# Moving the second pair of scores of the next batch to other places in a fused attention kernel

## The chip, the cores and the metric

The kernel runs on one core of one Trainium2 chip. The metric is the device time of one execution in microseconds (us). It is taken from runs of the whole program, and a profile of one execution stands beside it. Both versions compute the same values from the same instructions; only the order of some of them on three engines differs.

## The reference

The kernel is one gated block of a Flamingo model: cross attention from a context onto the text, then a feed-forward net with spiking neurons. Cut to what matters here:

```
# x (8, 224, 512), ctx (8, 750, 512), 8 heads of 64
ln  = layernorm(normed x)                                    # the 224 latents of a batch
q   = ln @ Wq
kv  = concat([layernorm(ctx), ln]) @ Wkv                     # 974 keys and values of a batch
sim = einsum('bhid,bhjd->bhij', q * 8, k)
sim = sim - max(sim, axis=-1)
out = einsum('bhij,bhjd->bhid', softmax(sim), v) @ Wout
x   = x + tanh(g_xattn) * out
x   = x + tanh(g_ffn) * spiking_ffn(layernorm(x))
```

The product of two fp32 matrices is made from three passes: each operand is split into a high part and a low part (suffixes `hi` and `lo` in the code), and high*high, low*high and high*low are added up.

## The kernel before, in words

Work runs over 8 batches. The 974 keys of a batch lie in 8 tiles of at most 128 rows. The 8 heads are taken as 4 pairs (p = 0 to 3), and each pair's scores are made in two halves of 4 key tiles each: `scores(b, p, 0)` fills the four score banks in PSUM with steps k = 0 and 1, and `scores(b, p, 1)` fills the same banks again with steps 2 and 3. Each engine has its own program, written out by hand in the order in which it runs; engines meet only at semaphores. One turn of the loop over batches finishes batch b and already starts batch b+1: its keys and queries, the scores of its pairs 0 and 1, and its values 0 to 3. The stretch at the end of a turn, from `attend(b, 3)` to the end of `batch`, is called the tail here. There are seven tails: one in a first turn written out by itself, six in the loop. The eighth batch has its own program without a tail.

What each engine does in a tail:

- PE (the matmul engine) makes `attend(b, 3)` (probabilities times values, 32 matmuls), `values(b+1, t)` (12 matmuls a tile), `max_transposes` and `max_rows` (small transposes on the way to the row maxima), `totals(b, 3)` (the softmax denominators) and the two halves of `scores(b+1, 1, ...)` (24 matmuls each).
- ACT copies scores from PSUM to `probs` (`copy_scores`, two copies a step), copies values from PSUM to `vals` (`copy_values`), takes exponentials, and makes the high part of each finished pair of heads (`heads_hi`).
- DVE folds the copied score steps into running maxima (`folds`, one for each step 1 to 3, two instructions each), turns these into row maxima (`maxima`, `query_maxima`, `row_maxima`), subtracts them (`subtract`, one for each head), divides the attended heads by their totals (`normalise`: a reciprocal and a multiplication) and makes the low part (`heads_lo`).
- POOL sums the probabilities of a pair over the key tiles (`denominators`).

The waits that the rest speaks of: `values(b, t)` for t = 2 to 5 takes the bank of the value tile two before it and so waits for that tile's copy; `heads_hi(b, p)` on ACT waits until `normalise(b, p)` is done on DVE; `copy_scores(b+1, 1, 0)` waits for `attend(b, 3)` and for the sums of `denominators(b, 3)`, since it overwrites those probabilities; the second half of a pair's scores waits for the copies of step 0 and the fold of step 1; and the first half waits for the folds of steps 2 and 3 of the pair before. In the code:

```
values, L584:      pe.wait_ge(v_done, b * VF + (t - 1))
heads_hi, L1182:   act.wait_ge(on_done, b * PAIRS + (p + 1))
copy_scores, L1092: act.wait_ge(dsum_done, b * PAIRS + (p - 1))
```

The next turn begins on PE with `values(b, 4)`, where b is now the new batch. On ACT it begins with `variances` and `copy_values(b, 3)`; in the eighth batch's own program it begins on PE with `out_projection(b - 1, ...)`, which waits for the copy of value tile 2 as well.

Of the kernel before, what the change touches and what calls it, by code (L numbers as in the profile page):

```python
# [51 lines left out]
def flamingo_block(nc, x, ctx_in, g_xattn, g_ffn, Wq, Wkv, Wout, gm, bm, gl, bl, WfcT, WprojT, out):  # L52
# [51 lines left out]
    with keep:  # L104
# [418 lines left out]
        def _(pe):  # L523
# [53 lines left out]
            def values(b, t, after_out=False, first=False):  # L577

                if t < 2:
                    pe.wait_ge(kq_done, (4, 8)[t] if first else b * 12 + (7 + t))  # L580
                elif t < 6:
                    if after_out:
                        pe.wait_ge(x1_done[t - 4], b + 1)
                    pe.wait_ge(v_done, b * VF + (t - 1))  # L584
                elif t == 6:
                    pe.wait_ge(v_done, b * VF + 6)
                else:
                    pe.wait_ge(kq_done, b * 12 + 9)
                product(value_bank(t)[0:ROWS[t], :], lambda i, k: xT[:, i, k, XS + AT[t]:XS + AT[t] + ROWS[t]],
                        lambda i, k: wv[:, i, k, :], DC).then_inc(v_mm, 1)  # L590

            def scores(b, p, half, first=False, last=False):

                s = p % 2
                pe.wait_ge(kq_done, b * 12 + (3 * p + 3))
                n = b * PAIRS + p
                for k in (2 * half, 2 * half + 1):
                    if k >= 2:
                        pe.wait_ge(*((s_copied, n * COPIES + 2) if k == 2 else (top_done, n * FOLDS + 2)))
                    elif p == 3 and last:  # L600
                        pe.wait_ge(z_lo, 2 * k + 2)
                    elif p == 3:
                        pe.wait_ge(xlo_done, b * 2 * DC + (3 * DC + 2 * k + 2))
                    elif first:
                        pe.wait_ge(xlo_done, DC + 2 * k + 2)
                    else:
                        pe.wait_ge(top_done, n * FOLDS - (2 if k == 0 else 0))
                    for t in (2 * k, 2 * k + 1):
                        for n_, (i, j) in enumerate(PASSES):
                            for e in range(2):  # L610
                                rows = slice(e * DH, (e + 1) * DH)
                                mm = pe.matmul(score[0:ROWS[t], 2 * (k % 2) + e, t % 2 * L:(t % 2 + 1) * L],  # L612
                                               kst[rows, s, i, AT[t]:AT[t] + ROWS[t]], qst[rows, s, j, :],
                                               start=(n_ == 0), stop=(n_ == 2))
                    mm.then_inc(s_mm, 1)
# [11 lines left out]
            def attend(b, p, bank=heads_out):  # L627

                pe.wait_ge(v_done, b * VF + VF)
                if bank is heads_out:  # L630
                    pe.wait_ge(on_done, b * PAIRS + p)
                pe.wait_ge(exp_done, b * HEADS + (2 * p + 2))
                for t in range(TILES):
                    if t >= VF:
                        pe.wait_ge(v_lat, b * VL + (t - VF + 1))
                    for e in range(2):
                        h = 2 * p + e
                        mm = pe.matmul(bank[e * DH:(e + 1) * DH, 0:L], vals[0:ROWS[t], t, h * DH:(h + 1) * DH],  # L638
                                       probs[0:ROWS[t], h % 4, t * L:(t + 1) * L],
                                       start=(t == 0), stop=(t == TILES - 1))  # L640
                mm.then_inc(pv_mm, 1)
# [92 lines left out]
            def batch(b, first=False):  # L734
                values(b, 4)
                values(b, 5)
                keys_queries(b, 2, (2,))
                max_transposes(b, 1)
                values(b, 6)
                max_rows(b, 1)  # L740
                values(b, 7)
                attend(b, 0)
                totals(b, 0)
                scores(b, 2, 0)
                keys_queries(b, 3, (0,))
                scores(b, 2, 1)
                keys_queries(b, 3, (1, 2))
                if first:
                    first_turn(b)
                else:  # L750
                    turn(b)
                keys_queries(b + 1, 0, (2,))
                keys_queries(b + 1, 1, (0,))
                keys_queries(b + 1, 1, (1,))
                max_transposes(b, 3)
                keys_queries(b + 1, 1, (2,))
                max_rows(b, 3)
                attend(b, 2)
                totals(b, 2)
                scores(b + 1, 0, 0)  # L760
                keys_queries(b + 1, 2, (0, 1))
                scores(b + 1, 0, 1)
                attend(b, 3)
                values(b + 1, 0)
                values(b + 1, 1)
                max_transposes(b + 1, 0)
                totals(b, 3)
                scores(b + 1, 1, 0)
                max_rows(b + 1, 0)
                values(b + 1, 2)  # L770
                values(b + 1, 3)
                scores(b + 1, 1, 1)

            def last_batch(b):
                out_projection(b - 1, 0, 1, behind=(v_done, b * VF + 3))
# [311 lines left out]
        def _(act):  # L1087
            def copy_scores(b, p, *steps, first=False):

                if not first and steps[0] == 0:  # L1090
                    act.wait_ge(pv_mm, b * PAIRS + (p - 1))
                    act.wait_ge(dsum_done, b * PAIRS + (p - 1))  # L1092
                for k in steps:
                    act.wait_ge(s_mm, (b * PAIRS + p) * STEPS_S + (k + 1))
                    r = ROWS[2 * k]
                    for e in range(2):
                        act.activation(probs[0:r, (2 * p + e) % 4, 2 * k * L:(2 * k + 2) * L],  # L1097
                                       score[0:r, 2 * (k % 2) + e, 0:2 * L], ACT.Copy).then_inc(s_copied, 1)
# [58 lines left out]
            def copy_values(b, *ts):  # L1157

                act.wait_ge(pv_mm, b * PAIRS)
                for t in ts:  # L1160
                    act.wait_ge(v_mm, b * TILES + (t + 1))
                    act.activation(vals[0:ROWS[t], t, :], value_bank(t)[0:ROWS[t], :], ACT.Copy).then_inc(v_done, 1)
# [178 lines left out]
            def batch(b, first=False):  # L1341
                if first:
                    first_turn(b)
                else:
                    turn(b)
                heads_hi(b, 1)
                kq_hi_parts(b + 1, 1, 0, 1, 2)
                copy_scores(b + 1, 0, 0, 1)
                exponentials(b, 6)
                exponentials(b, 7)  # L1350
                copy_scores(b + 1, 0, 2)
                kq_hi_parts(b + 1, 2, 0)
                heads_hi(b, 2)
                copy_scores(b + 1, 0, 3)
                kq_hi_parts(b + 1, 2, 1)
                copy_values(b + 1, 0, 1)
                copy_scores(b + 1, 1, 0, 1)
                heads_hi(b, 3)
                copy_values(b + 1, 2)
                exponentials(b + 1, 0)  # L1360
                copy_scores(b + 1, 1, 2, 3)

            def split_hi(i, w, *ks):
                for k in ks:
# [124 lines left out]
        def _(dve):  # L1489
# [294 lines left out]
            def batch(b, first=False, ahead=True):  # L1784
                if first:
                    first_turn(b)
                else:
                    turn(b)
                folds(b, 3, 2)
                kq_lo_parts(b + 1, 0, 2)  # L1790
                folds(b, 3, 3)
                maxima(b, 3)
                kq_lo_parts(b + 1, 1, 0)
                heads_lo(b, 1)
                query_maxima(b, 3)
                kq_lo_parts(b + 1, 1, 1, 2)
                subtract(b, 6)
                subtract(b, 7)
                folds(b + 1, 0, 1)
                normalise(b, 2)  # L1800
                if ahead:
                    statistics(b + 2, 0)
                folds(b + 1, 0, 2)
                kq_lo_parts(b + 1, 2, 0)
                heads_lo(b, 2)
                kq_lo_parts(b + 1, 2, 1)
                folds(b + 1, 0, 3)
                maxima(b + 1, 0)
                if ahead:
                    statistics(b + 2, 1)  # L1810
                query_maxima(b + 1, 0)
                normalise(b, 3)
                subtract(b + 1, 0)
                folds(b + 1, 1, 1)
                heads_lo(b, 3)
                subtract(b + 1, 1)
                folds(b + 1, 1, 2, 3)

            def split_lo(i, w, *ks):
                for k in ks:  # L1820
# [316 lines left out]
```

## Time and profile before

| | before |
|---|---|
| time, median of 3 runs | 1039.9 us (1039.87 to 1040.29) |
| span of the profiled execution, first to last instruction | 1037.8 us |
| PE busy | 1024.2 us (99%) |
| DVE busy | 714.2 us (69%) |
| ACT busy | 576.7 us (56%) |
| POOL busy | 312.1 us (30%) |

The span counts from the first to the last instruction of the profiled execution, and the device time also holds what lies around it; for the profiled execution only the span is listed. The difference between the median and the span is 2.1 us. A busy engine is one that executes instructions; waits on semaphores are not counted. A share is a mean over the whole program, which has an attention part (about the first 690 us, eight batches of about 87 us) and a feed-forward part.

### The profile page before, as it was taken

The page shows a single profiled execution, that of the slowest core. Times are in us where ns is not written, and L with a number is a line of the kernel's source. Part 1 is how long each engine was busy: PE and PEld are TensorE (multiplying, and loading weights), DVE is VectorE, ACT ScalarE, POOL GpSimd, SP SyncE. Part 2 cuts the span into 40 slices and gives each one's busy share as a digit, 9 for nine tenths or more (in the row PEclk, how much of TensorE's full clock was granted, in tenths as well). Part 3 has the DMA queues.
Part 4 walks back from the last instruction along what each step waited for, and adds up shares of the span by engine and source line. Part 5 has one row for each costly group of instructions (what it writes and reads, how often), then busy time and mean ns, then how long its engine had stood idle before and what let it go on. Part 6 is the DMA issues. An engine that isn't in the chain of part 4 may idle for free.

```text
span 1037.8 us, 18632 instructions
## 1 busy us (share of the span) xinstructions
PE 1024.2 (99%) x6919; PEld 841.8 (81%) x6919; DVE 714.2 (69%) x1155; ACT 576.7 (56%) x1117; POOL 312.1 (30%) x289
## 2 busy tenths in 40 slices
PE   6999999999999999999999999999999999999998
PEld 5878778878877887887887788777788888998888
DVE  6589978887896897888789687879434223343342
ACT  6668476566457647656645764466446423455520
POOL 5444543445335344334533535334000000000000
PEclk9999999999999999999999999999999999999999
DMA  6402001200300300120030020132430000200111
GB/s 199 137 1 78 2 1 43 72 1 0 112 0 0 112 1 0 37 75 0 0 112 0 0 76 0 36 92 59 153 122 21 1 1 21 102 1 21 41 61 42
DMA packets 32231, 47.53 MB, mean 46 GB/s; under 512 B 2617, under 2 KB 11849, under 8 KB 32185
## 3 DMA queue, kind: packets, MB, share of 16 engines
q1 hardware_dynamic: 32132, 46.87, 14.3%
q8 instruction: 30, 0.49, 0.2%
q14 instruction: 16, 0.13, 0.0%
q10 hardware_dynamic: 53, 0.04, 0.0%
HBM read 39.56 MB, written 7.34 MB: 45 GB/s over the span
## 4 chain that ended last, share of the span: by engine, by line
PE 95%; DVE 3%; DMA 1%; issue 1%; ACT 0%; SPq 0%; DVEq 0%; ACTq 0%
PE work L529 40%; PE work L688 14%; PE score L701 14%; PE heads_out L638 10%; PE score L612 9%; PE score L544 2%; PE heads_out L650 1%; PE score L958 1%; PE work L855 1%; DVE top L1500 1%; DMA vals<-in_L_xattn_Wkv 1%; DVE on L1584 1%; PE maxes L625 1%; DVE probs L1536 1%; PE heads_out L529 0%
## 5 line engine op out<-in xcount | busy, mean ns | idle before, releaser
L2015 POOL TENSOR_TENSOR dsum<-dsum,probs 128x448 f32<-128x448 f32 (+1 forms) x186 | 220.5, 1186 | 14.6
L529 PE MATMUL work<-wv,xT 128*128 128x512 f32 (+2 forms) x768 | 186.5, 397 | 0.5 <-DVE kst L1549 0.5
L529 PEld LDWEIGHTS work<-wv,xT 128*128 128x128 f32 (+2 forms) x768 | 137.4, 183 | 36.9 <-issue 2.3
L529 PE MATMUL work<-xT,wk 128*128 128x512 f32 (+3 forms) x708 | 167.2, 388 | 0.0
L688 PE MATMUL work<-zT,wf 128*128 128x512 f32 (+1 forms) x768 | 164.0, 364 | 0.0
L1097 ACT ACTIVATE probs<-score 128x448 f32<-128x448 f32 (+2 forms) x256 | 119.3, 548 | 75.5 <-PE score L612 75.5
L688 PEld LDWEIGHTS work<-zT,wf 128*128 128x128 f32 x768 | 131.5, 189 | 22.9 <-issue 0.7
L529 PEld LDWEIGHTS work<-xT,wk 128*128 128x128 f32 x708 | 129.4, 188 | 24.2 <-DVE qst L1554 0.5
L1536 DVE TENSOR_TENSOR probs<-probs,maxes 128x1792 f32<-128x1792 f32 x64 | 128.4, 2016 | 1.1
L2012 POOL TENSOR_TENSOR dsum<-probs 128x448 f32<-128x448 f32 x31 | 35.8, 1155 | 277.7 <-ACT probs L1103 277.7
L701 PE MATMUL score<-hT,wp 128*128 128x512 f32 (+1 forms) x576 | 117.4, 354 | 0.0
L1675 DVE TENSOR_TENSOR hT<-h,hT 128x512 fp32r<-128x512 f32 (+1 forms) x48 | 29.2, 607 | 123.8 <-ACT hT L1232 123.7
L2020 POOL TENSOR_TENSOR rstd<-ve,halfneg 128x4 f32<-128x4 f32 (+1 forms) x22 | 25.3, 1148 | 284.5 <-ACT ve L1203 201.5
L701 PEld LDWEIGHTS score<-hT,wp 128*128 128x128 f32 x576 | 96.0, 189 | 14.9
L612 PEld LDWEIGHTS score<-qst,kst 64*128 64x128 f32 (+2 forms) x1536 | 87.7, 181 | 21.2 <-issue 21.0
L1220 ACT ACTIVATE relu<-work 128x512 f32<-128x512 f32 (+1 forms) x64 | 34.8, 543 | 123.0 <-PE work L688 122.8
L638 PE MATMUL heads_out<-probs,vals 128*64 128x224 f32 (+1 forms) x992 | 100.8, 355 | 0.0
L1102 ACT ACTIVATE probs<-probs 128x1344 f32<-128x1344 f32 x64 | 85.6, 1338 | 27.1 <-DVE probs L1536 26.7
L612 PE MATMUL score<-qst,kst 64*128 64x224 f32 (+2 forms) x1536 | 99.8, 275 | 0.0
L638 PEld LDWEIGHTS heads_out<-probs,vals 128*64 128x64 f32 (+1 forms) x992 | 68.2, 136 | 26.7 <-issue 5.5
L1500 DVE TENSOR_TENSOR top<-score,top 112x448 f32<-112x448 f32 (+1 forms) x128 | 72.1, 617 | 16.5 <-ACT probs L1097 16.1
L1549 DVE SCALAR_TENSOR_TENSOR kst<-work,shift,kst 128x224 fp32r<-128x224 f32 (+4 forms) x93 | 48.6, 550 | 25.7 <-ACT kst L1129 14.5
(209 smaller groups left out, 1344.2 us busy)
## 6 DMA issues: line engine op xcount, KB each, us to landing
xin<-in_ctx SPq DMA_DIRECT2D x28, 256.0 KB, 3.9
neuron<-in_L_ffn_W_fc SPq DMA_DIRECT2D x16, 256.0 KB, 3.1
neuron<-in_L_ffn_W_proj SPq DMA_DIRECT2D x16, 256.0 KB, 2.8
xin<-in_ctx SPq DMA_DIRECT2D x14, 238.0 KB
xin<-in_x SPq DMA_DIRECT2D x14, 224.0 KB, 7.5
zt<-x_scratch SPq DMA_DIRECT2D x3, 1024.0 KB, 5.9
fin<-x_scratch SPq DMA_DIRECT2D x3, 1024.0 KB, 5.7
out<-fin SPq DMA_DIRECT2D x10, 256.0 KB, 2.0
```

The lines of the kernel that those rows point to most:

```text
L529: mm = pe.matmul(bank, lhs(i, k), rhs(j, k), start=(n == 0), stop=(n == len(passes) * chunks - 1))
L612: mm = pe.matmul(score[0:ROWS[t], 2 * (k % 2) + e, t % 2 * L:(t % 2 + 1) * L], kst[rows, s, i, AT[t]:AT[t] + ROWS[t]], qst[rows, s, j, :], ...
L638: mm = pe.matmul(bank[e * DH:(e + 1) * DH, 0:L], vals[0:ROWS[t], t, h * DH:(h + 1) * DH], probs[0:ROWS[t], h % 4, t * L:(t + 1) * L], star ...
L688: mm = pe.matmul(up_bank(j)[:, 0:n], wf[:, w, j, k * P:(k + 1) * P], zT[:, a_, k, 0:n], start=(m == 0 and k == 0), stop=(m == len(PASSES) ...
L701: mm = pe.matmul(score[:, d, 0:n], wp[:, w, j, d * P:(d + 1) * P], h_part(g, j, a_)[:, 0:n], start=(j == 0 and m == 0), stop=(j == FC - 1 ...
L1097: act.activation(probs[0:r, (2 * p + e) % 4, 2 * k * L:(2 * k + 2) * L], score[0:r, 2 * (k % 2) + e, 0:2 * L], ACT.Copy).then_inc(s_copied, 1)
L1102: act.activation(probs[:, h % 4, 0:CTX_TILES * L], probs[:, h % 4, 0:CTX_TILES * L], ACT.Exp)
L1500: dve.tensor_tensor(top[0:r, e, :], score[0:r, 2 * (k % 2) + e, 0:2 * L], other, ALU.max).then_inc(top_done, 1)
L1536: dve.tensor_tensor(v, v, row.to_broadcast([P, TILES, L]), ALU.subtract).then_inc(sub_done, 1)
L1549: ins = dve.scalar_tensor_tensor(kst[:, s, 1, lo:hi], bank[:, lo - at:hi - at], shift[:, 0, c, v:v + 1], kst[:, s, 0, lo:hi].bitcast(F32), ...
L2012: pool.tensor_tensor(total, tile(0), tile(1), ALU.add).then_inc(dchain, 1)
L2015: pool.tensor_tensor(total[0:ROWS[t]], total[0:ROWS[t]], tile(t), ALU.add).then_inc(dchain if t < TILES - 1 else dsum_done, 1)
```

## The change: where the two halves of the next batch's second pair of scores stand

On PE the first half, `scores(b+1, 1, 0)`, moves from behind `totals(b, 3)` to directly behind `attend(b, 3)`. The second half, `scores(b+1, 1, 1)`, moves from the end of the turn, behind values 2 and 3, to directly behind `totals(b, 3)`. The programs of ACT and DVE are put in an order that goes with it. Nothing is added or taken away.

```
 # PE, batch
                 attend(b, 3)
+                scores(b + 1, 1, 0)
                 values(b + 1, 0)
                 values(b + 1, 1)
                 max_transposes(b + 1, 0)
                 totals(b, 3)
-                scores(b + 1, 1, 0)
+                scores(b + 1, 1, 1)
                 max_rows(b + 1, 0)
                 values(b + 1, 2)
                 values(b + 1, 3)
-                scores(b + 1, 1, 1)
 # ACT, batch
-                copy_scores(b + 1, 0, 2)
+                copy_scores(b + 1, 0, 2, 3)
                 kq_hi_parts(b + 1, 2, 0)
                 heads_hi(b, 2)
-                copy_scores(b + 1, 0, 3)
                 kq_hi_parts(b + 1, 2, 1)
+                copy_scores(b + 1, 1, 0, 1)
                 copy_values(b + 1, 0, 1)
-                copy_scores(b + 1, 1, 0, 1)
+                copy_scores(b + 1, 1, 2, 3)
                 heads_hi(b, 3)
                 copy_values(b + 1, 2)
                 exponentials(b + 1, 0)
-                copy_scores(b + 1, 1, 2, 3)
 # DVE, batch
-                folds(b + 1, 0, 2)
+                folds(b + 1, 0, 2, 3)
                 kq_lo_parts(b + 1, 2, 0)
                 heads_lo(b, 2)
                 kq_lo_parts(b + 1, 2, 1)
-                folds(b + 1, 0, 3)
                 maxima(b + 1, 0)
                 if ahead:
                     statistics(b + 2, 1)
+                folds(b + 1, 1, 1)
                 query_maxima(b + 1, 0)
+                folds(b + 1, 1, 2, 3)
+                subtract(b + 1, 0)
                 normalise(b, 3)
-                subtract(b + 1, 0)
-                folds(b + 1, 1, 1)
                 heads_lo(b, 3)
                 subtract(b + 1, 1)
-                folds(b + 1, 1, 2, 3)
```

What the instructions of ACT's tail are, before, in the first turn (the loop's turns have the same order; `vals<-work` is a copy of values, `oT<-on` the high part of the heads, `probs<-score` a copy of scores, `probs<-probs` an exponential):

```order
L1162 ACTIVATE vals<-work 128x512 x2
L1097 ACTIVATE probs<-score 128x448 x4
L1184 ACTIVATE oT<-on,shift 128x224
L1162 ACTIVATE vals<-work 128x512
L1102 ACTIVATE probs<-probs 128x1344
L1103 ACTIVATE probs<-probs 112x448
L1097 ACTIVATE probs<-score 119x448 x2
L1097 ACTIVATE probs<-score 112x448 x2
```

And now:

```order
L1097 ACTIVATE probs<-score 128x448 x4
L1162 ACTIVATE vals<-work 128x512 x2
L1097 ACTIVATE probs<-score 119x448 x2
L1097 ACTIVATE probs<-score 112x448 x2
L1184 ACTIVATE oT<-on,shift 128x224
L1162 ACTIVATE vals<-work 128x512
L1102 ACTIVATE probs<-probs 128x1344
L1103 ACTIVATE probs<-probs 112x448
```

The four copies of the second half moved from the end of the tail to a place ahead of the heads' high part and of the third copy of values.

The same place on DVE, before, from the end of the statistics to the end of the tail (`on<-heads_out` with the reciprocal ahead of it is `normalise(b, 3)`, `maxes<-maxes` and `probs<-probs,maxes` are `subtract`, `top<-score` are folds):

```order
L1519 TENSOR_REDUCE qmax<-maxes 14x128
L1584 RECIPROCAL on<-heads_out 128x224
L1586 TENSOR_TENSOR on<-heads_out,on 128x224
L1526 STREAM_TRANSPOSE maxes<-maxes 128x448
L1536 TENSOR_TENSOR probs<-probs,maxes 128x1792
L1500 TENSOR_TENSOR top<-score,probs 128x448 x2
L1591 SCALAR_TENSOR_TENSOR oT<-on,shift,oT 128x224
L1536 TENSOR_TENSOR probs<-probs,maxes 128x1792
L1500 TENSOR_TENSOR top<-score,top 119x448 x2
L1500 TENSOR_TENSOR top<-score,top 112x448 x2
```

And now (line numbers of DVE are one smaller in the changed file):

```order
L1499 TENSOR_TENSOR top<-score,probs 128x448 x2
L1518 TENSOR_REDUCE qmax<-maxes 14x128
L1499 TENSOR_TENSOR top<-score,top 119x448 x2
L1499 TENSOR_TENSOR top<-score,top 112x448 x2
L1525 STREAM_TRANSPOSE maxes<-maxes 128x448
L1535 TENSOR_TENSOR probs<-probs,maxes 128x1792
L1583 RECIPROCAL on<-heads_out 128x224
L1585 TENSOR_TENSOR on<-heads_out,on 128x224
L1590 SCALAR_TENSOR_TENSOR oT<-on,shift,oT 128x224
L1535 TENSOR_TENSOR probs<-probs,maxes 128x1792
```

All the folds of the second pair and the first subtraction moved ahead of the division by the totals, which was the second entry and is now the seventh.

## Rows read from the trace of the kernel before

**Rows 1.** Profile page: span, and busy time of each engine.

```profile
span 1037.8 us, 18632 instructions
PE 1024.2 (99%) x6919; PEld 841.8 (81%) x6919; DVE 714.2 (69%) x1155; ACT 576.7 (56%) x1117; POOL 312.1 (30%) x289
```

**Rows 2.** Timeline of PE, third tail: start, length, engine, line, operation, count.

```profile
294.00 3.25 PE L638 MATMUL heads_out<-probs,vals 128*64 128x224 f32 x32
297.18 5.75 PE L529 MATMUL work<-wv,xT 128*128 128x512 f32 x24
...
302.97 0.60 PE L650 MATMUL heads_out<-dsum,ones 128*64 128x224 f32 x4
303.50 1.60 PE L612 MATMUL score<-qst,kst 64*128 64x224 f32 x24
305.03 0.39 PE L625 MATMUL maxes<-ident,qmax 128*128 128x14 f32 x2
305.27 5.69 PE L529 MATMUL work<-wv,xT 128*128 128x512 f32 x24
310.90 1.52 PE L612 MATMUL score<-qst,kst 64*119 64x224 f32 x24
312.35 5.84 PE L529 MATMUL work<-wv,xT 128*119 128x512 f32 x24
318.03 1.50 PE L529 MATMUL work<-xT,wq 128*128 128x226 f32 x12
```

**Rows 3.** Timeline of DVE, same tail; in brackets: idle before it, and releaser.

```profile
294.60 1.16 DVE L1500 TENSOR_TENSOR top<-score,top 119x448 f32<-119x448 f32 x2 [0.29 <-ACT probs L1097]
...
303.76 0.65 DVE L1519 TENSOR_REDUCE qmax<-maxes 14x128 f32<-14x512 f32 x1
304.33 1.53 DVE L1584 RECIPROCAL on<-heads_out 128x224 f32<-128x224 f32 x1
305.90 0.39 DVE L1586 TENSOR_TENSOR on<-heads_out,on 128x224 f32<-128x224 f32 x1
306.21 0.66 DVE L1526 STREAM_TRANSPOSE maxes<-maxes 128x448 f32<-128x448 f32 x1
306.90 2.02 DVE L1536 TENSOR_TENSOR probs<-probs,maxes 128x1792 f32<-128x1792 f32 x1
308.84 1.15 DVE L1500 TENSOR_TENSOR top<-score,probs 128x448 f32<-128x448 f32 x2
...
312.94 2.22 DVE L1500 TENSOR_TENSOR top<-score,top 119x448 f32<-119x448 f32 x4 [0.66 <-ACT probs L1097]
315.19 0.62 DVE L1508 TENSOR_TENSOR top<-top 128x448 f32<-128x448 f32 x1
```

**Rows 4.** Timeline of POOL, same tail: the denominators of the batch's last pair.

```profile
293.04 7.62 POOL L2015 TENSOR_TENSOR dsum<-dsum,probs 128x448 f32<-128x448 f32 x6
```

**Rows 5.** Timeline of ACT, same tail.

```profile
306.33 0.48 ACT L1184 ACTIVATE oT<-on,shift 128x224 fp32r<-128x224 f32 x1
308.28 0.60 ACT L1162 ACTIVATE vals<-work 128x512 f32<-128x512 f32 x1 [1.47 <-PE work L529]
308.95 1.33 ACT L1102 ACTIVATE probs<-probs 128x1344 f32<-128x1344 f32 x1
310.19 0.56 ACT L1103 ACTIVATE probs<-probs 112x448 f32<-112x448 f32 x1
311.83 1.85 ACT L1097 ACTIVATE probs<-score 119x448 f32<-119x448 f32 x4 [1.08 <-PE score L612]
313.54 0.23 ACT L1138 ACTIVATE nmu<-mv 128x4 f32<-128x4 f32 x1
...
314.29 0.61 ACT L1162 ACTIVATE vals<-work 128x512 f32<-128x512 f32 x1
```

**Rows 6.** Stretches: each engine's busy time, granted clock (PEclk), DMA share, GB/s.

```profile
0.00:5.00 5.00, 0.00 (x0) 0.00 (x0) 1.40 (x11) 1.49 (x2) 4.10 (x10) 1.00 0.56 195
5.00:10.00 5.00, 2.97 (x14) 2.96 (x15) 3.49 (x15) 2.13 (x5) 3.23 (x7) 1.00 0.89 284
```

More of the change, by code:

```diff
@@ L763, in batch @@
                 attend(b, 3)
+                scores(b + 1, 1, 0)
                 values(b + 1, 0)
@@ L767, in batch @@
                 totals(b, 3)
-                scores(b + 1, 1, 0)
+                scores(b + 1, 1, 1)
                 max_rows(b + 1, 0)
@@ L771, in batch @@
                 values(b + 1, 3)
-                scores(b + 1, 1, 1)
             def last_batch(b):
@@ L1350, in batch @@
                 exponentials(b, 7)
-                copy_scores(b + 1, 0, 2)
+                copy_scores(b + 1, 0, 2, 3)
                 kq_hi_parts(b + 1, 2, 0)
                 heads_hi(b, 2)
-                copy_scores(b + 1, 0, 3)
                 kq_hi_parts(b + 1, 2, 1)
+                copy_scores(b + 1, 1, 0, 1)
                 copy_values(b + 1, 0, 1)
-                copy_scores(b + 1, 1, 0, 1)
+                copy_scores(b + 1, 1, 2, 3)
                 heads_hi(b, 3)
@@ L1360, in batch @@
                 exponentials(b + 1, 0)
-                copy_scores(b + 1, 1, 2, 3)
             def split_hi(i, w, *ks):
@@ L1802, in batch @@
                     statistics(b + 2, 0)
-                folds(b + 1, 0, 2)
+                folds(b + 1, 0, 2, 3)
                 kq_lo_parts(b + 1, 2, 0)
@@ L1806, in batch @@
                 kq_lo_parts(b + 1, 2, 1)
-                folds(b + 1, 0, 3)
                 maxima(b + 1, 0)
@@ L1810, in batch @@
                     statistics(b + 2, 1)
+                folds(b + 1, 1, 1)
                 query_maxima(b + 1, 0)
+                folds(b + 1, 1, 2, 3)
+                subtract(b + 1, 0)
                 normalise(b, 3)
-                subtract(b + 1, 0)
-                folds(b + 1, 1, 1)
                 heads_lo(b, 3)
                 subtract(b + 1, 1)
-                folds(b + 1, 1, 2, 3)
             def split_lo(i, w, *ks):
```

## The prediction, made before the changed kernel had run

> **What bounds the kernel now.** I read the page first: PE is busy for 1024.2 of 1037.8 us, and the next engine, DVE, for 714.2 [rows 1]. So the reader should ask one question of every edit: does it give PE less to do, or does it make PE wait? The timelines of the four engines over one tail answer it. PE's rows of the third tail follow each other without an idle gap from the attention of the last pair at 294.00 to the next batch's queries at 318.03 [rows 2]. The other six tails show the same order at the same distances, so one stands for seven. Nothing waits there that the change could shorten. The same matmuls run in another order, so a gain can only come from the seams between them, and a loss from every wait that the new order makes PE meet.
>
> **PE's new order, if nothing waits.** I write it on the clock of the third tail. The first half takes 303.50 to 305.03 = 1.53 us, the second 310.90 to 312.35 = 1.45 us [rows 2]. Directly behind attend the first half runs from 297.18 to 298.71; values 0 and 1, the transpose and the totals each start 1.53 later than now, the totals at 304.50; the second half runs from 304.50 + 0.53 = 305.03 to 306.48; `max_rows` takes 0.24; values 2 and 3 start at 306.72 and take 5.63 as now, so `values(b+1, 4)` of the next turn starts at 312.35, exactly where it starts today [rows 2]. The order alone is worth nothing.
>
> **The waits of the first half.** It needs the folds of steps 2 and 3 of the pair before. DVE starts the first of these at 294.60, and four folds in a row take 312.94 to 315.19 = 2.25 us, so both are through at 296.85, before PE arrives at 297.18 [rows 2, 3]. The first half waits for nothing, with 0.3 us to spare, and more for its second step. The pair-0 parts that the folds overtake on DVE are done before value tile 0 is due, which is now 1.5 us later.
>
> **The waits of the second half.** Its step 2 needs the copies of step 0, which wait for POOL's sums: 293.04 + 7.62 = 300.66 [rows 4]. Four copies take about 1.85 [rows 5], so they end at about 302.6, well before 305.03. The copies of values 0 and 1 queued behind them end by about 303.1 and 305.1, before values 2 and 3 ask for them at 306.7 and 309.5. Its step 3 needs the fold of step 1, which DVE takes up where it now makes `query_maxima`, at 303.76 [rows 3], and ends 1.1 later, at about 304.9; PE asks for it at about 305.8. `query_maxima` follows by 305.5, and `max_rows` asks at 306.48. No wait here either, with 0.9 us to spare.
>
> **The wait that appears.** On ACT the copy of value tile 2 stands behind `heads_hi(b, 3)`, as before. Before, that costs nothing: the division it waits for ends at 305.90 + 0.39 = 306.29, `heads_hi` runs at 306.33, and the copy at 308.28, as soon as PE has made the tile [rows 3, 5]. Now DVE takes the division only behind the folds of the second half and the first subtraction, and both engines work in the order written. So I follow the chain from PE's second half:
>
> - second half starts 305.03; its first copy 0.93 later (310.90 to 311.83 now) [rows 2, 5]: 305.96
> - first fold of it 1.11 later (311.83 to 312.94) [rows 3, 5]: 307.07
> - four folds, 2.25: 309.32 [rows 3]
> - `row_maxima` 306.21 to 306.90 = 0.69, subtraction 306.90 to 308.84 = 1.94 [rows 3]: 311.95
> - reciprocal 304.33 to 305.90 = 1.57, multiplication 0.39 [rows 3]: 313.91
> - ACT starts 0.03 after DVE's end (subtraction ends 308.92, exponential starts 308.95 [rows 3, 5]); `heads_hi` lasts 0.48, and the next instruction starts about 0.09 before such an end, as 308.95 + 1.33 against 310.19 shows [rows 5]: 314.33
> - copy of values 0.60 [rows 5], and about 0.05, my estimate from the 0.03 above, until PE moves: 314.98
>
> `values(b+1, 4)` needs this copy, because it overwrites a bank used by tile 2, and PE stands ready at 312.35. It waits 314.98 - 312.35 = 2.63 us. Put otherwise: the chain from the start of the second half is 9.95 us long, and PE has 1.45 + 0.24 + 5.63 = 7.32 us of work to cover it.
>
> **What is late next.** Behind that copy ACT has an exponential (1.24 to its second part, then 0.56, of which the next starts about 0.1 early: 1.7), `variances` (313.54 to 314.29 = 0.75) and the copy of value 3 [rows 5]. It ends at 314.33 + 0.50 + 1.70 + 0.75 + 0.60 = 317.88, and PE wants it for values 5 after half of the 5.68 us that values 4 and 5 take [rows 2], at 314.98 + 2.84 = 317.82: with 0.05 for the signal another 0.1 us. The copy of value 4 stands one exponential later, at 317.8 + 1.7 + 0.6 = 320.1, and PE asks for it after values 5, at 317.92 + 2.84 = 320.76: in time. The rest of the turn has waits on PE everywhere, so the late engines are back in step, and all start the next tail as they would have. The eighth batch starts with the output projection, which needs the same copy: 2.63 again, without the 0.1.
>
> **The sum.** Seven tails of 2.63 = 18.4, six turns of 0.1 = 0.6: 19.0 us. PE is the bound to the end, so nothing gives them back: the span goes from 1037.8 to 1056.8. The 2.1 us between span and median I leave as they are: 1039.9 + 19.0 = 1058.9 us.
>
> **The rivals.** About 0.2%, 2 us, is what a measurement of this kernel can tell from no change.
>
> *No change, 1039.9 us:* the copy is there when PE asks. For this the chain of 9.95 would have to fit in 7.32. Its terms are lengths measured side by side, and the largest, folds, subtraction and division, lie on one engine that has to do them one by one. Against it is also that in the trace ACT is empty for 1.47 us ahead of that copy and does not start the exponential behind it early [rows 5]. 3 in 100.
>
> *Faster:* the place is the seams. The same kind of half takes 1.53 in one place and 1.45 in another [rows 2]. If each of five changed seams in a tail gave 0.1, that would be 0.5 x 7 = 3.5 us, 1036.4. It decides only if the wait of 2.63 is not there at all, and then from 0.3 us a tail. 2 in 100.
>
> *More waits, about 1064 to 1073 us:* the second half is itself late, because DVE comes to the fold of step 1 later than at 303.76 or the copies of step 0 start later. Beyond the 0.9 us to spare each microsecond moves the whole chain and costs 7 us; 1 to 2 us more give 1066 to 1073. For it speaks that DVE is the busier of the two, against it that every step up to there is only exchanged with its neighbours. 5 in 100.
>
> *A slower clock, about 1079 us:* PE has no gap of this size in the tails today; a gap of 2.6 us in each could cost clock as well. The granted clock stands at 1.00, the 2.4 GHz level, in a stretch of 5 us in which PE does nothing and in the next, in which it starts [rows 6], which speaks against it. If the clock did fall to the 1.2 GHz level for the length of one value product, 2.84 us [rows 2] would become 5.68, 20 us in seven tails: 1058.9 + 20 = 1079. 4 in 100. The Trainium skill, "TensorE: Matmul & The Clock Gate", section "HAM oscillation — how this bites in real kernels", warns of this: a loop in which PE idles for long enough each time runs its next matmuls at half clock, every time. By that rule the time would be the 1079; by the row it is 1058.9.
>
> **How the numbers follow.** My forecast has 86 in 100. Its own range: the terms could each be off by some 0.1 us, and how ACT and DVE overlap at the two hand-overs by 0.3, together 0.7 a tail, 5 us: 1054 to 1064. That leaves out about 14 in 100 by the rivals and a little of its own, so it is also my range, with the low end a little lower, at 1053, since a wait that PE partly hides behind loading weights would shorten it. Slower has 86 + 5 + 4 = 95 in 100, faster 2, no change 3.
>
> **What would show it.** In the changed profile the first `work<-wv,xT` of a turn stands behind an idle gap of 2.6 us on PE, put down to ACT's copy of values; that copy stands behind `heads_hi`, and `heads_hi` has idled about 6 us for the multiplication on DVE. No gap ahead of either half of the scores, and one of about 0.1 us ahead of values 5. PE's busy time stays at 1024. I am wrong if the gap is not at values 4, or if a gap stands ahead of the second half.

## The result: 1061.3 us, 2.0% slower

| | before | changed |
|---|---|---|
| time, median of 5 runs each | 1039.87 us (1038.48 to 1040.29) | 1061.27 us (1057.99 to 1062.81) |
| ratio to before, 95% interval | | 1.0203 [1.0191, 1.0214] |
| span of the profiled execution | 1037.8 us | 1060.9 us |
| PE busy | 1024.2 us | 1029.4 us |

Two things stand out: the time went up by 21.4 us, and its spread went from 1.8 to 4.8 us. Both come from one gap on PE, as the rest shows. On the page of the changed kernel [rows 1 for before] the span and the engines read:

```profile
span 1060.9 us, 18626 instructions
PE 1029.4 (97%) x6919; PEld 844.3 (80%) x6919; DVE 714.6 (67%) x1155; ACT 575.2 (54%) x1117; POOL 311.2 (29%) x289
```

The span is 23.1 us longer, and PE is busy for 5.2 us more, with the same number of matmuls. PE's timeline of the third tail (start, length, engine, line, operation, count; in brackets the idle time ahead of it and what ended it) answers to [rows 2]:

```profile
300.02 3.25 PE L638 MATMUL heads_out<-probs,vals 128*64 128x224 f32 x32
303.20 1.60 PE L612 MATMUL score<-qst,kst 64*128 64x224 f32 x24
304.73 5.75 PE L529 MATMUL work<-wv,xT 128*128 128x512 f32 x24
310.32 0.27 PE L620 MATMUL maxes<-ident,rmax 128*14 128x128 f32 x1
310.52 0.60 PE L650 MATMUL heads_out<-dsum,ones 128*64 128x224 f32 x4
311.05 1.50 PE L612 MATMUL score<-qst,kst 64*119 64x224 f32 x24
312.48 0.39 PE L625 MATMUL maxes<-ident,qmax 128*128 128x14 f32 x2
312.72 5.73 PE L529 MATMUL work<-wv,xT 128*128 128x512 f32 x24
320.88 7.39 PE L529 MATMUL work<-wv,xT 128*119 128x512 f32 x24 [2.43 <-ACT vals L1162]
```

Neither half of the scores waits. One gap stands in the tail, 2.43 us ahead of values 4, ended by ACT's copy of values. And values 4 and 5, which took 5.84 us before [rows 2], take 7.39. DVE, from the fold of step 1 on, shows why the copy is late; it answers to [rows 3]:

```profile
309.75 1.12 DVE L1499 TENSOR_TENSOR top<-score,probs 128x448 f32<-128x448 f32 x2
310.79 0.67 DVE L1518 TENSOR_REDUCE qmax<-maxes 14x128 f32<-14x512 f32 x1
313.09 2.22 DVE L1499 TENSOR_TENSOR top<-score,top 119x448 f32<-119x448 f32 x4 [1.63 <-ACT probs L1097]
315.22 0.65 DVE L1525 STREAM_TRANSPOSE maxes<-maxes 128x448 f32<-128x448 f32 x1
315.91 2.02 DVE L1535 TENSOR_TENSOR probs<-probs,maxes 128x1792 f32<-128x1792 f32 x1
317.85 1.55 DVE L1583 RECIPROCAL on<-heads_out 128x224 f32<-128x224 f32 x1
319.43 0.39 DVE L1585 TENSOR_TENSOR on<-heads_out,on 128x224 f32<-128x224 f32 x1
```

The totals that the reciprocal needs were there at about 311; it runs at 317.85, behind the folds and the subtraction. ACT, same tail [rows 5 for before]:

```profile
311.98 1.85 ACT L1097 ACTIVATE probs<-score 119x448 f32<-119x448 f32 x4 [0.86 <-PE score L612]
319.86 0.48 ACT L1184 ACTIVATE oT<-on,shift 128x224 fp32r<-128x224 f32 x1 [6.03 <-DVE on L1585]
320.25 0.58 ACT L1162 ACTIVATE vals<-work 128x512 f32<-128x512 f32 x1
```

ACT stands for 6.03 us at `heads_hi`, and the copy of value tile 2, whose matmuls ended near 315.5, has to wait behind it. PE starts 0.05 us after the copy ends (320.25 + 0.58 = 320.83 against 320.88).

The longer matmuls are the clock. These are stretches of the same tail: the length, the busy time (and count) of PE, of its weight loads, of DVE, ACT and POOL, then the granted clock as a share of the full 2.4 GHz level, the DMA share and GB/s:

```profile
320.00:321.00 1.00, 0.12 (x1) 0.12 (x2) 0.62 (x2) 1.00 (x3) 0.00 (x0) 1.00 0.00 0
321.00:322.00 1.00, 1.00 (x5) 0.79 (x6) 1.00 (x1) 1.00 (x2) 0.00 (x0) 1.00 0.00 0
322.00:323.00 1.00, 1.00 (x5) 0.73 (x4) 1.00 (x2) 1.00 (x7) 0.13 (x1) 0.65 0.00 0
323.00:324.00 1.00, 1.00 (x4) 0.78 (x3) 0.96 (x2) 1.00 (x4) 1.00 (x1) 0.50 0.00 0
324.00:325.00 1.00, 1.00 (x4) 0.67 (x4) 0.62 (x1) 1.00 (x2) 0.92 (x3) 0.50 0.00 0
325.00:326.00 1.00, 1.00 (x4) 0.79 (x3) 0.00 (x0) 1.00 (x3) 0.92 (x3) 0.64 0.00 0
```

The clock is at 1.00 through the gap and falls to 0.50, the 1.2 GHz level, about 1.4 us after PE has gone back to work (at 322.3, from the 0.65 of its stretch); it is back at 1.00 from 326 on. This does not happen behind every gap. All seven, on PE's timeline:

```profile
141.02 7.40 PE L529 MATMUL work<-wv,xT 128*119 128x512 f32 x24 [2.33 <-ACT vals L1162]
...
231.69 5.97 PE L529 MATMUL work<-wv,xT 128*119 128x512 f32 x24 [2.43 <-ACT vals L1162]
...
320.88 7.39 PE L529 MATMUL work<-wv,xT 128*119 128x512 f32 x24 [2.43 <-ACT vals L1162]
...
411.46 7.18 PE L529 MATMUL work<-wv,xT 128*119 128x512 f32 x24 [2.43 <-ACT vals L1162]
...
501.93 7.40 PE L529 MATMUL work<-wv,xT 128*119 128x512 f32 x24 [2.43 <-ACT vals L1162]
...
592.61 5.96 PE L529 MATMUL work<-wv,xT 128*119 128x512 f32 x24 [2.43 <-ACT vals L1162]
...
681.81 5.77 PE L529 MATMUL work<-wo,oT 128*128 128x512 f32 x24 [2.42 <-DVE oT L1590]
```

Read the second column: four of seven have the slow clock (7.2 to 7.4 us), three do not. The seventh row belongs to the eighth batch, which starts with the output projection. That waits for the heads' low part on DVE (L1590) too, and here this and the copy of value tile 2 both end at 681.67 (681.22 + 0.45 and 681.09 + 0.58), both behind the late division. From one gap to the next it is 89.2 us where the clock held (231.69 to 320.88) and 90.47 to 90.68 where it fell, so a fall costs about 1.4 us. The sum: gaps 16.9, four falls 5.6, and six turns in which the way from one gap to the next is 0.16 longer than the old turn of 86.61 us plus the gap, 1.0; that is 23.5, and the first tail came 0.4 us earlier than before in this execution. Together the 23.1 us of the span.

### The profile page after: what moved, and what is told of

Same layout as the page of the kernel before. It is cut to its first block, busy times and chain, and to the rows that moved or that the text cites. A ratio compares the mean times of both kernels' runs of the same rounds, so it can differ in the third digit from the quotient of the medians.

```text
span 1060.9 us, 18626 instructions
## 1 busy us (share of the span) xinstructions
PE 1029.4 (97%) x6919; PEld 844.3 (80%) x6919; DVE 714.6 (67%) x1155; ACT 575.2 (54%) x1117; POOL 311.2 (29%) x289
## 4 chain that ended last, share of the span: by engine, by line
PE 89%; DVE 6%; issue 3%; ACT 1%; DMA 1%; ACTq 0%; DVEq 0%
PE work L529 36%; PE work L688 14%; PE score L701 13%; PE heads_out L638 9%; PE score L612 8%; PE score L544 2%; DVE top L1499 2%; DVE on L1583 2%; PE heads_out L650 1%; PE score L958 1%; PE work L855 1%; DMA vectors<-in_L_xattn_bl 1%; DVE probs L1535 1%; ACT probs L1097 1%; DVE maxes L1525 1%
## 5 line engine op out<-in xcount | busy, mean ns | idle before, releaser
L529 PE MATMUL work<-wv,xT 128*128 128x512 f32 (+2 forms) x768 | 193.0, 407 | 14.9 <-ACT vals L1162 14.5
L529 PEld LDWEIGHTS work<-wv,xT 128*128 128x128 f32 (+2 forms) x768 | 141.5, 188 | 53.9 <-ACT vals L1162 17.6
```

The lines of the kernel that those rows point to most:

```text
L529: mm = pe.matmul(bank, lhs(i, k), rhs(j, k), start=(n == 0), stop=(n == len(passes) * chunks - 1))
```

## The experiments

My theory behind the result: the copy of value tile 2 is late because the division of the last pair stands behind the folds and the subtraction on DVE, and `heads_hi`, which waits for it, stands ahead of that copy on ACT. On top of the gap, PE loses clock behind it in some tails. The rivals: the new order of PE itself, or the load of four copies in a row on ACT, make the gap; and the clock falls for some other reason.

**The division early.** In the changed kernel, on DVE:

```
                 query_maxima(b + 1, 0)
+                normalise(b, 3)
                 folds(b + 1, 1, 2, 3)
                 subtract(b + 1, 0)
-                normalise(b, 3)
                 heads_lo(b, 3)
```

> The changed kernel with one part undone: DVE makes the division of the last pair behind the query maxima, ahead of the folds of steps 2 and 3 and of the subtraction. My theory (the copy of value tile 2 is late only because the division stands behind 4.9 us of folds, row maxima and subtraction): the idle gap of 2.4 us ahead of values 4 is gone in all seven tails, and with it the falls of the granted clock; a wait of up to 0.1 us at values 5 may stay, because the subtraction ends a little later. Time 1039.9 to 1041.5 us. Rival (the second half's four copies on ACT, or PE's new order itself, make the gap): the gap stays and the time is 1058 to 1062 us.

Measured: 1040.19 us (10 runs, 1038.85 to 1040.91) against 1039.26 of before (19 runs), ratio 1.0008 [0.9999, 1.0018], granted clock 1.000 in the profiled execution and 0.998 to 1.000 over the runs. On PE, in the third tail, the gap is gone, and values 2 to 5 run as one stretch:

```profile
303.94 1.50 PE L612 MATMUL score<-qst,kst 64*119 64x224 f32 x24
305.37 0.39 PE L625 MATMUL maxes<-ident,qmax 128*128 128x14 f32 x2
305.61 11.53 PE L529 MATMUL work<-wv,xT 128*128 128x512 f32 x48
316.98 1.50 PE L529 MATMUL work<-xT,wq 128*128 128x226 f32 x12
```

ACT takes the heads' high part straight behind the copies, and the copy of tile 2 as soon as PE has made the tile:

```profile
304.87 1.84 ACT L1097 ACTIVATE probs<-score 119x448 f32<-119x448 f32 x4 [0.86 <-PE score L612]
306.58 0.51 ACT L1184 ACTIVATE oT<-on,shift 128x224 fp32r<-128x224 f32 x1
308.66 0.60 ACT L1162 ACTIVATE vals<-work 128x512 f32<-128x512 f32 x1 [1.58 <-PE work L529]
```

One pair of instructions in another place takes the 21 us away to within 1 us, and PE's new order and the four copies in a row are still there. So neither of these makes the gap by itself. The new order gains nothing either.

**The copy ahead of the heads.** In the changed kernel, on ACT:

```
                 copy_scores(b + 1, 1, 2, 3)
-                heads_hi(b, 3)
                 copy_values(b + 1, 2)
+                heads_hi(b, 3)
                 exponentials(b + 1, 0)
```

> The changed kernel with ACT copying value tile 2 ahead of the heads' high part, and the high part ahead of the first exponential. My theory of queues worked in order: values 4 waits no more, but the exponential, the variances and the copy of value tile 3 now stand behind the late division, so the copy of tile 3 ends about 2.2 us after PE asks for it: the gap moves from values 4 to values 5 (in the eighth batch to the second part of the output projection, 1.4 us). Time about 1055 us plus 1.5 us for each tail in which the clock falls, 1054 to 1061 us. Rival (only the copy of tile 2 is on the way, whatever stands behind it has room): no gap, 1039.9 to 1041 us.

Measured: 1055.78 us (4 runs, 1053.75 to 1059.64), ratio 1.0153 [1.0136, 1.017], granted clock 0.995 to 0.999. On PE, two of the seven gaps, and the last one, in the eighth batch:

```profile
144.16 4.38 PE L529 MATMUL work<-wv,xT 128*119 128x512 f32 x12 [2.04 <-ACT vals L1162]
...
234.47 3.06 PE L529 MATMUL work<-wv,xT 128*119 128x512 f32 x12 [2.13 <-ACT vals L1162]
...
677.02 7.38 PE L529 MATMUL work<-wo,oT 128*128 128x512 f32 x24 [2.33 <-DVE oT L1590]
```

In the first six the stretch behind the gap now has 12 matmuls: it is values 5, and values 4 did not wait. So the gap has moved one product on, as the queue has it: ACT's exponential, variances and copy of tile 3 stand behind the division as the copy of tile 2 did. Only at the eighth batch was I off: there the first part of the output projection waits for the heads' low part on DVE as well, and the gap is 2.33 us, not 1.4. In this profiled execution the clock fell behind three of the seven gaps: the first (4.38 us for 12 matmuls), the sixth (4.54) and the seventh (7.38 for 24).

**First half alone.** Only the first half of the scores moves; the second goes back behind values 3, and DVE takes the division ahead of the subtraction again:

```
 # PE
                 attend(b, 3)
                 scores(b + 1, 1, 0)
                 values(b + 1, 0)
+                max_transposes(b + 1, 0)
                 values(b + 1, 1)
-                max_transposes(b + 1, 0)
                 totals(b, 3)
-                scores(b + 1, 1, 1)
                 max_rows(b + 1, 0)
                 values(b + 1, 2)
                 values(b + 1, 3)
+                scores(b + 1, 1, 1)
 # DVE
-                folds(b + 1, 1, 1)
                 query_maxima(b + 1, 0)
-                folds(b + 1, 1, 2, 3)
+                normalise(b, 3)
                 subtract(b + 1, 0)
-                normalise(b, 3)
+                folds(b + 1, 1, 1)
                 heads_lo(b, 3)
                 subtract(b + 1, 1)
+                folds(b + 1, 1, 2, 3)
```

On ACT the copies of steps 2 and 3 go back behind the first exponential.

> Only the first half of the scores moves to directly behind attend (with the transpose of the maxima one value tile earlier, so that the row maxima have cover); the second half stays behind values 2 and 3, and the division stands ahead of the subtraction as in the kernel before. Theory (PE has no idle time in a tail and its work does not change): no gap, 1039.9 plus or minus 1 us. Rival (the seam between attend and the first half, or the folds that it needs early, cost or give something): a change of 0.1 to 1 us a tail, 1033 to 1047 us, and a gap ahead of the first half if it is the folds.

Measured: 1039.95 us (10 runs), ratio 1.0008 [0.9998, 1.0017]; PE shows no idle time in any tail. The place directly behind attend costs nothing and gives nothing that these runs can tell from zero.

**The gap filled.** Behind values 3 on PE, in the changed kernel:

```
                 values(b + 1, 3)
+                pe.wait_ge(top_done, (b + 1) * PAIRS * FOLDS + 2 * FOLDS)
+                for i in range(21):
+                    pe.transpose(score[:, i % 4, 0:P], ident[:, :], ident[:, :])
```

The transposes write into the score banks, so they first wait until the second pair's folds are done.

> The changed kernel with 21 small transposes (2.2 us of work whose result nobody reads) on PE between values 3 and values 4, where it idles for 2.4 us. Theory (the falls of the granted clock behind the gap come from PE having idled in it): the wait for the copy stays, so values 4 start as late as in the changed kernel, but the clock is 1.000 in every tail; values 4 and 5 always take about 5.9 us. Time about 1039.9 + 7 x 2.43 = 1057 us in every run, with a spread under 1 us where the changed kernel had 4.8. Rival (the falls have another cause): 1058 to 1063 us with falls in one to four tails, as in the changed kernel.

Measured: 1056.82 us (4 runs, 1056.54 to 1057.72), ratio 1.0173 [1.0156, 1.019], granted clock 1.000 in each of the four. The spread is 1.2 us, a little more than the 1 us that I expected. The third tail on PE:

```profile
316.03 2.46 PE L775 MATMUL score<-ident 128*128 128x128 f32 x21
318.61 5.96 PE L529 MATMUL work<-wv,xT 128*119 128x512 f32 x24
```

Work of no use in the gap makes the kernel faster. It stands 1056.82 - 1039.26 = 17.6 us above the before that was measured beside it, the changed kernel 21.4 above its own: 3.8 us less, and the two intervals of the ratio do not touch. Values 4 start as late as ever (8.15 us after values 2 here, 310.46 to 318.61, and 8.16 in the changed kernel), but at the full clock. This splits the result in two: 17.6 us are the wait, 2.5 a tail, and what the changed kernel has beyond that is clock.

**The gap half filled, and a longer gap.** The first has 10 transposes instead of 21. The second is the changed kernel with the division one subtraction later:

```
                 subtract(b + 1, 0)
-                normalise(b, 3)
-                heads_lo(b, 3)
                 subtract(b + 1, 1)
+                normalise(b, 3)
+                heads_lo(b, 3)
```

> The changed kernel with 10 instead of 21 small transposes of no use between values 3 and values 4: PE works for the first 1.1 us of the gap and idles for the last 1.3 us. Values 4 still start as late, so without a fall of the clock the time is that of the filled gap, 1056.8 us. Theory (it is the idle time that costs clock, so less of it costs less): no fall or at most one in a run, 1056.5 to 1058.5 us. Rival (any idle gap ahead of the values products, however short, does it): one to four falls of 1.4 us as in the changed kernel, 1058 to 1063 us.

> The changed kernel with the division of the last pair one subtraction (1.94 us) later still on DVE. Theory: the gap ahead of values 4 grows by that 1.94 us to about 4.4 us idle in each of the seven tails, 1039.3 + 7 x 4.5 = 1071 us without falls of the clock, and the clock falls in more of the tails than the one to four of the changed kernel, five to seven at 1.4 to 2 us each: 1078 to 1085 us. Rival (falls hit a tail by chance, whatever the length of the gap): one to four falls, 1072 to 1077 us. Rival to the chain (the division is not what the copy waits for): the gap stays at 2.4 us, 1058 to 1063 us.

Measured, half filled: 1057.24 us (4 runs, 1056.73 to 1057.46) against 1039.90 of before (7 runs), ratio 1.0165 [1.0148, 1.0182], clock 0.999 to 1.000. A row of PE's timeline, third tail:

```profile
319.59 5.96 PE L529 MATMUL work<-wv,xT 128*119 128x512 f32 x24 [1.33 <-ACT vals L1165]
```

Measured, longer gap: 1083.21 us (4 runs, 1082.04 to 1083.93) against the same 1039.90, ratio 1.0412 [1.0395, 1.0429], clock 0.984 to 0.986. PE's timeline, second and third tail:

```profile
236.97 7.40 PE L529 MATMUL work<-wv,xT 128*119 128x512 f32 x24 [4.36 <-ACT vals L1162]
...
329.52 7.41 PE L529 MATMUL work<-wv,xT 128*119 128x512 f32 x24 [4.36 <-ACT vals L1162]
```

The gap grew from 2.43 to 4.36, by 1.93, the one subtraction of 1.94 us that I had put ahead: the chain runs through the division. In the profiled executions the clock fell behind none of seven gaps of 1.3 us (values 4 and 5 took 5.96 or 5.97 us each time), three of seven of 2.0 to 2.3 us (the copy ahead of the heads), four of seven of 2.4 us, and all seven of 4.4 us (7.2 to 8.7 us). The mean clocks of the other runs go the same way: 0.999 to 1.000 with the short gap, 0.984 to 0.986 with the long one. The rival that falls come by chance, whatever the length of the gap, is out. Why equal gaps differ stays open.

None of the seven new versions beats the kernel before. In that kernel PE works without a gap through its tails, and none of the seven gives it less to do; the two that have no gap either, the division early and the first half alone, are level with it.

## Why the prediction was right, and where it missed

- *No gap at either half of the scores:* so it was, in all seven tails. The copies behind the sums of POOL, the folds of the pair before and the fold of step 1 were all in time.
- *The gap ahead of values 4, seven times, from the late division:* shown. The place and the chain were as written, and taking the division out of the chain takes the gap away, in all seven places. In the eighth batch the prediction named only the copy; the output projection waits for the heads' low part as well, which ended at the same time, so that the 2.4 us there came out right partly by luck. The seams that might have made it faster gave nothing.
- *Its size, 2.63 us:* idle were 2.43, and the wait costs 2.5 a tail by the filled gap. The term that I mis-sized is "four folds, 2.25". In the row it came from, the next instruction waits for the last fold before it starts; in the chain the next one is a transpose that does not use the fold's result, and four folds took 313.09 to 315.22 = 2.13. The rest of the difference is that idle time counts from the modelled end of the last matmul, 312.72 + 5.73, which is 0.1 us after the point at which the next would have started.
- *0.1 us at values 5:* values 4 and 5 took 5.96 where the clock held, 5.84 before: 0.12. The stretch shows no idle time of its own for it, but in the second tail the copy of tile 3 ended at 234.55 (233.97 + 0.58) and values 5 started at 234.61, as close behind it as values 4 behind theirs. That fits a short wait for this copy; no run took the copy away to show it.
- *The sum, 19.0 us at full clock:* 17.6 by the filled gap. *PE's busy time, to stay at 1024:* it is 1029.4, and the slower clock is what it grew by.
- *The clock:* here the step failed. I gave the slower clock 4 in 100 and took the granted clock of 1.00 in the first 10 us of the program for evidence against it [rows 6]. That row stands at the start of the program, and told nothing of a gap between dense matmuls. The rival was half right: the clock fell to the 1.2 GHz level as it said, in four of seven tails and not in all, and a fall cost 1.4 us, not 2.84. The Trainium skill, "TensorE: Matmul & The Clock Gate", section "HAM oscillation — how this bites in real kernels", tells of this loss for a loop whose waits are 3 to 5 us long, and there it comes at "Every single K-tile." The trace agrees as to the kind of loss and differs in its conditions: gaps of 2.43 us already brought it, and in four of seven tails only.

The row's 1.00 is not borne out by the matmuls of its stretch either. On PE, in the kernel before:

```profile
8.55 1.91 PE L841 MATMUL score<-ident,xin 128*128 128x128 f32 x8
```

These eight transposes took 0.24 us each, and the 21 of the same shape in the filled gap, at a clock of 1.00, 2.46 us or 0.12 each. They ran at half that pace, so this 1.00 was no evidence against the rival; a clock read from a row has to be held against the lengths of the matmuls in it.

- *1058.9 us:* near the measured 1061.3, which is inside the range, but partly by luck, because two misses work against each other: the waits were 1.4 us shorter than forecast, and falls of the clock, which the forecast left out, added 3.8 us at the median. The five runs lie 0.6 to 5.4 us above 1039.87 + 17.56 = 1057.43.

## What to carry to other kernels

On engines that work in the order written, moving work forward is also moving other work back: look for the instruction that now stands behind it and is short, early and waited for by something else; here it was a division whose result PE did not need yet, but behind whose consumer on ACT a copy for PE was queued. Count from the moved work to the next thing that the bound engine asks for, and compare with what that engine has to do meanwhile (9.8 us against 7.3 here). Where a full engine gets a gap, price its clock too, and look at the spread of the runs: it was an early sign here.

## What was not expected of the hardware

The granted clock fell at no fixed distance from the gap. In the third tail it fell about 1.4 us after PE had gone back to work; in the fourth, where PE resumed at 411.46, the stretch from 411 on is already almost wholly at the lower level:

```profile
411.00:412.00 1.00, 0.54 (x1) 0.47 (x2) 1.00 (x2) 1.00 (x2) 0.00 (x0) 0.52 0.00 0
```

Each of the four times it stayed at the 1.2 GHz level for about 3.4 us (322.3 to 325.7 in the stretches further up). How many falls a run has seems to change from run to run: the five runs of the changed kernel had mean clocks of 0.993, 0.995, 0.998, 0.995 and 0.996 and times of 1062.81, 1061.43, 1057.99, 1061.27 and 1060.38 us, the slower the lower the clock. Only the first of them was traced, with four falls. A mean of 0.998 also stands in one run of the early division, which has no such gap, so the third run may have had one fall or none. Useless transposes in the gap made a kernel 3.8 us faster.
